# A norm product, a merge and a low part change places at the start of a convolution kernel, and idle products stand on both sides of two group sums

## The chip, the cores and the metric

The kernel runs on the 8 cores of one Trainium2 chip. Each core has its own TensorE (matrix products), VectorE, ScalarE, GpSimd and SyncE, which run side by side and meet through semaphores; profiles call them PE, DVE, ACT, POOL and SP. Each core gets one image, and all get the whole filter. The metric is the device time of the slowest core in microseconds; lower is better.

## The reference

Group norm over 32 groups of 8 channels, a 3x3 convolution with 256 input and 256 output channels, a low-rank addition to its filter, and a residual:

```python
x = x + conv(_gn(x), W0) + 2.0 * einsum('or,brhw->bohw', lora_B, conv(_gn(x), A_kern))
# x: (8, 256, 80, 80) float32; W0: (256, 256, 3, 3); rank 8
# _gn: mean and variance of each group of 8 channels over the whole image, eps 1e-5
```

## The kernel before, in words

A core's image is 256 channels by 80 by 80, held as two channel halves c = 0 and 1 of 128 partitions. The convolution is done by a transform along the rows: sums and differences of rows (`start_transform`, `end_transform`) give six "points" per tile of four output rows; each point has a filter of its own, and the products of all points are added back to output rows. Each float32 operand is split in two float16 parts, a high one (ScalarE: `round_w` for the filter, `round_hi` and `round_first_hi` for the image) and a low one (VectorE: `lo_w` for the filter, `round_lo` for the image); three passes of products (high by high, low image by high filter, high image by low filter) replace a float32 product. The work is cut into six units, two points and one image half each; unit 0 is done for c = 0 first and then for c = 1, so that the products of c = 0 can start while c = 1 is still being loaded and measured.

What happens ahead of that, in the first 47 us, is where the change lies:

- **Filter.** For each channel half five low-rank products of TensorE (line 960, four of 512 columns and one of 256, with 16 or 8 rows, float32) give the low-rank part of nine taps; VectorE adds each to the filter in `merge(n)`, n = 0 to 9 (line 556). In parallel ScalarE sums the squares of the filter as its four parts land (line 414), and TensorE adds these over the partitions in one "norm product" (line 954). From it VectorE makes one scale for the whole filter in seven small steps, `take_w_scale` (lines 688 to 704). `round_w(n)` on ScalarE (line 436) and `lo_w(n)` on VectorE (line 710) need the scale, and need the filter merged; `lo_w(n)` needs `round_w(n)`. Numbers 0 and 1 are points 0 and 5 of c = 0, numbers 2 and 3 those of c = 1.
- **Statistics.** ScalarE takes two quarters of the image (`take_stats`, lines 397 and 402), VectorE the other two in eight pieces of 400 (`take_pieces`, line 585). For c = 0 VectorE joins them (line 620), TensorE adds them over the groups with a 128 by 128 matrix of ones and zeros (line 970, two "group sums", first for mean and variance, then for the squared deviation of the means), and VectorE goes on with `neg_mean` (line 624), `var` (line 635) and `row_scale`. For c = 1 the group sums are made on VectorE alone (lines 591 to 599).
- **Idle products.** TensorE multiplies zeros (16 early ones at line 943, 12 at line 975), into a bank that nobody reads before it is overwritten.

Nothing plans the order: each engine runs its instructions in the order in which the code of its block issues them, and waits at semaphores. SyncE issues all loads at the start (low-rank factors, filter, image) and the stores at the end. In what follows "the joining" is the instruction of line 620, and "the second stretch" is the products of unit 0 for c = 1.

Of the kernel before, what the change touches and what calls it, by code (L numbers as in the profile page):

```python
# [16 lines left out]
ALU = mybir.AluOpType  # L17
# [8 lines left out]
P = 128  # L26
# [3 lines left out]
TAP_COLS = TAPS * CH  # L30
MERGES = (TAPS * TAPS + 1) // 2
# [1 line left out]
LORA_B = TAPS * TAPS * CH  # L33
NORM_BANK, NORM_COL = 4, CH

WARM_BANK, WARM_PRODUCTS, WARM_COLS = 3, 12, 256
EARLY_BANK, EARLY_PRODUCTS = 7, 16
W_PARTS = ((0, 6), (6, 9))
TILE_ROWS = 4
# [40 lines left out]
FOLDED = 2 * NC  # L80
# [5 lines left out]
PIECES = QUARTER // PIECE  # L86
# [26 lines left out]
def build(nc, x, w0t, lora_t, out):  # L113
# [3 lines left out]
    with ExitStack() as ctx:  # L117
# [172 lines left out]
        def g_tile(n):  # L290
            c, j = W_ORDER[n]
            if j in PAIR_A:
                return prod[:, c, j - 1, 0:TAP_COLS]
            kh = {0: 0, 5: 2, 3: 2, 4: 0}[j]
            return w_full[:, c, TAPS * kh:TAPS * (kh + 1), :].rearrange("p t n -> p (t n)")

        def w_part(w, n):
            c, j = W_ORDER[n]
            return w[:, c, j, :, :].rearrange("p t n -> p (t n)")
# [240 lines left out]
        def _(dve):  # L540
# [10 lines left out]
            def merge(n):  # L551

                part, delta = merge_part(n)
                dve.wait_ge(squares_ready, 2 + 2 * (n // MERGES) + (2 if n % MERGES >= 3 else 1))
                dve.wait_ge(delta_ready, n + 1)
                nc.vector.scalar_tensor_tensor(out=part, in0=delta, scalar=LORA_SCALE, in1=part,  # L556
                                               op0=ALU.mult, op1=ALU.add).then_inc(merged, 1)
# [21 lines left out]
            def take_pieces(c, which):  # L579
                for n in which:  # L580
                    q, piece = DVE_PIECES[c][n]
                    at = len(ACT_QUARTERS) + 2 * n

                    dve.wait_ge(x_loaded[c][q + (q == QUARTERS - 1 and piece >= PIECES // 2)], 16)
                    nc.vector.bn_stats(stats[:, c, at:at + 2, :].rearrange("p n k -> p (n k)"),  # L585
                                       quarter(c, q)[:, piece * PIECE:(piece + 1) * PIECE]).then_inc(pieces_ready, 1)
# [117 lines left out]
                nc.vector.tensor_scalar(w_scale[:], w_inverse[:], W_SCALE / ROOT_SHIFT, None, ALU.mult  # L704
                                        ).then_inc(w_scale_ready, 1)

            def lo_w(n):

                dve.wait_ge(whi_ready, n + 1)
                nc.vector.scalar_tensor_tensor(out=w_part(w_lo, n), in0=g_tile(n), scalar=w_scale[:],  # L710
                                               in1=w_part(w_hi, n), op0=ALU.mult, op1=ALU.subtract
                                               ).then_inc(wlo_ready, 1)

            def lo_w_pair(s):
                for n in range(2 * NC * s, 2 * NC * (s + 1)):
# [124 lines left out]
            make_group_ones()  # L840
            for n in range(MERGES + 1):
                merge(n)
            take_w_scale()
            merge(6)
            lo_w(0)
            merge(7)
            take_pieces(0, range(2))
            merge(8)
            take_pieces(0, range(2, PIECES))
            merge(9)  # L850
            take_pieces(0, range(PIECES, len(DVE_PIECES[0])))
            take_first_moments(lambda: lo_w(1), lambda: None)
            take_scale(0, lambda: centre(0, 0, 0), lambda: start_transform(0, 0, 0, 0),
                       lambda: end_transform(0, 0, 0, 0))
            start_transform(0, 0, 0, 1)
# [12 lines left out]
            start_transform(0, 1, 1)  # L868
            round_lo(0, 1, 0)
            end_transform(0, 1, 1)  # L870
            for n in range(2, FOLDED):
                lo_w(n)
            start_transform(1, 0)
            round_lo(0, 1, 1)
            end_transform(1, 0)
# [63 lines left out]
        def _(pe):  # L939
# [6 lines left out]
            for n in range(NC * MERGES):  # L946
                c, m = n // MERGES, n % MERGES
                rows, cols = (2 * RANK, 2 * CH) if m < MERGES - 1 else (RANK, CH)
                if n == MERGES + 1:

                    pe.wait_ge(merged, NORM_BANK + 1)
                    pe.wait_ge(consts_ready, CONSTS)
                    pe.wait_ge(squares_ready, 2 * NC + 2)
                    nc.tensor.matmul(ps[:, NORM_BANK, NORM_COL:NORM_COL + 2 * NC + 2], ones[:], squares[:],
                                     start=True, stop=True).then_inc(norm2_ready, 1)
                if n >= 8:

                    pe.wait_ge(merged, n - 7)
                at = 2 * m * CH + c * P
                nc.tensor.matmul(ps[:, n % 8, 0:cols], lora[0:rows, at:at + P], lora_bb[0:rows, 0:cols],  # L960
                                 start=True, stop=True).then_inc(delta_ready, 1)
# [3 lines left out]

            pe.wait_ge(groups_ready, P // 32)
            pe.wait_ge(w_scale_ready, 1)
            for n, (rows, columns) in enumerate(((turn_in[:, 0:2], slice(0, 2)), (dev_in[:, 0:1], slice(2, 3)))):
                pe.wait_ge(sums_wanted, n + 1)
                nc.tensor.matmul(ps[:, NORM_BANK, NORM_COL + columns.start:NORM_COL + columns.stop], group_ones[:], rows,  # L970
                                 start=True, stop=True).then_inc(sums_ready, 1)

            pe.wait_ge(merged, WARM_BANK + 1)
            for _ in range(WARM_PRODUCTS):
                nc.tensor.matmul(ps[:, WARM_BANK, 0:WARM_COLS], warm[:, 0:P], warm[:, P:], start=True, stop=True)

            pe.wait_ge(merged, NC * MERGES)
# [108 lines left out]
```

## Time and profile before

| | |
|---|---|
| median of 3 runs | 188.75 us (188.58 to 188.89) |
| the profiled execution's own time | 188.69 us |
| span of its slowest core (core 3) | 186.9 us; the eight cores 185.3 to 186.9 |
| outside the span | 1.8 us |
| busy in the span | PE 169.5 us (91%), DVE 166.5 (89%), ACT 83.0 (44%), POOL 3.5 (2%) |
| chain that ended last | PE 72%, DVE 15%, DMA 5% |
| chain, by line | line 986 (the products of the convolution) 70% |
| loads | 9.07 MB read, mostly in the first 33 us |

The busy shares are means over a start of some 47 us, in which loads, statistics and filter work alternate, and a long middle in which TensorE runs through. The change touches only the start, so the rows below come from there. A timeline row gives the start, the time from the first to the last instruction of the group, the engine, the line, the operation and, in brackets, how long the engine was idle just before and who released it.

### The profile page before, as it was taken

What the parts mean: (1) busy time and instruction counts of PE and PEld (TensorE: products, weight loads), DVE (VectorE), ACT (ScalarE), POOL (GpSimd) and SP (SyncE); (2) the same over time, 40 slices, a digit from 0 to 9 for tenths busy, and PEclk for the clock granted to TensorE, in tenths of its full rate; (3) what the DMA queues carried; (4) which work ended last, traced back from release to release, by engine and by line L of the source; (5) the groups of instructions that cost most, each with busy time, mean ns of one, the idle gap of its engine ahead of it and who ended that gap; (6) DMA issues with size and microseconds to landing.
All of it is one profiled execution on the core that took longest, in us unless ns stands there. A gap on an engine that the chain in (4) does not pass through costs nothing.

```text
span 186.9 us, 2353 instructions; the slowest of 8 cores (185.3 to 186.9 us)
## 1 busy us (share of the span) xinstructions
PE 169.5 (91%) x936; PEld 96.4 (52%) x936; DVE 166.5 (89%) x204; ACT 83.0 (44%) x90; POOL 3.5 (2%) x43
## 2 busy tenths in 40 slices
PE   7855917999999999999999999999999999999980
PEld 4312314455555555555555555555555555555570
DVE  3063998899999999999999999999999999999982
ACT  3838887797769564634374080014550111000000
POOL 5000001000000000000000000000000000000000
PEclk9955555699999999999999999999999999999999
DMA  3999998000000000000000000000000000664727
GB/s 74 274 293 330 325 350 290 10 0 0 2 0 0 4 0 0 0 4 0 0 0 4 0 0 2 0 4 0 0 0 0 4 0 0 260 263 182 307 107 288
DMA packets 2938, 15.76 MB, mean 84 GB/s; under 512 B 344, under 2 KB 352, under 8 KB 2528
## 3 DMA queue, kind: packets, MB, share of 16 engines
q1 hardware_dynamic: 2928, 15.62, 24.0%
q8 instruction: 7, 0.11, 0.2%
q14 instruction: 3, 0.02, 0.0%
HBM read 9.07 MB, written 6.55 MB: 84 GB/s over the span
## 4 chain that ended last, share of the span: by engine, by line
PE 72%; DVE 15%; DMA 5%; issue 2%; ACT 2%; SPq 1%; POOL 0%; DVEq 0%; POOLq 0%
PE ps L986 70%; DMA w_full<-w0t_dram 5%; DVE stats L585 4%; DVE xs L935 2%; DVE common L738 1%; DVE t_rows L754 1%; ACT w_lo L414 1%; DVE w_full L556 1%; PE ps L960 1%; DVE w_lo L710 1%; DVE xs L682 1%; ACT u L460 1%; DVE u L774 1%; SPq L307 0%; PE ps L970 0%
## 5 line engine op out<-in xcount | busy, mean ns | idle before, releaser
L986 PE MATMUL ps<-u,w_hi 128*128 128x395 f16 (+3 forms) x588 | 104.7, 333 | 1.5 <-ACT u L460 1.5
L986 PEld LDWEIGHTS ps<-u,w_hi 128*128 128x128 f16 x588 | 57.5, 99 | 44.2 <-issue 3.4
L986 PE MATMUL ps<-u,w_lo 128*128 128x395 f16 (+3 forms) x294 | 53.9, 329 | 0.0
L986 PEld LDWEIGHTS ps<-u,w_lo 128*128 128x128 f16 x294 | 28.6, 98 | 20.2
L472 ACT ACTIVATE prod<-ps,bias,evac_scale 128x800 f32<-128x800 f32 x16 | 15.5, 1013 | 28.1 <-PE ps L986 15.1
L450 ACT ACTIVATE u<-t_rows,row_scale 128x1600 f16<-128x1600 f32 (+1 forms) x12 | 18.2, 1516 | 13.2 <-DVE t_rows L764 9.6
L774 DVE SCALAR_TENSOR_TENSOR u<-t_rows,row_scale,u 128x1600 f16<-128x1600 f32 (+1 forms) x14 | 22.7, 1642 | 1.2 <-ACT u L460 0.7
L738 DVE SCALAR_TENSOR_TENSOR common<-xs 128x1600 f32<-128x1600 f32 (+2 forms) x16 | 22.5, 1403 | 0.0
L556 DVE SCALAR_TENSOR_TENSOR w_full<-ps,w_full 128x512 f32<-128x512 f32 (+1 forms) x10 | 6.0, 632 | 9.9 <-ACT w_lo L414 8.9
L960 PE MATMUL ps<-common 16*128 16x512 f32 (+1 forms) x20 | 12.9, 811 | 0.7 <-DMA common<-lora_dram 0.7
L804 DVE SCALAR_TENSOR_TENSOR xs<-prod,xs 128x800 f32<-128x800 f32 x12 | 11.2, 984 | 0.0
L470 ACT ACTIVATE prod<-ps,evac_scale 128x800 f32<-128x800 f32 x4 | 3.7, 928 | 16.3 <-PE ps L986 16.3
L836 DVE TENSOR_TENSOR xs<-prod,xs 128x1600 f32<-128x1600 f32 x6 | 10.8, 1822 | 0.1
L427 ACT ACTIVATE xs<-xs,neg_mean 128x1600 f32<-128x1600 f32 (+2 forms) x7 | 10.7, 1539 | 0.1
L935 DVE SCALAR_TENSOR_TENSOR xs<-ps,evac_scale,xs 128x400 f32<-128x400 f32 (+2 forms) x20 | 9.3, 542 | 0.6 <-PE ps L986 0.6
L960 PEld LDWEIGHTS ps<-common 16*128 16x128 f32 (+1 forms) x20 | 5.1, 262 | 6.8 <-issue 5.4
L761 DVE SCALAR_TENSOR_TENSOR t_rows<-common 128x800 f32<-128x800 f32 x8 | 7.9, 993 | 0.3
L585 DVE BATCH_NORM_STATS2 stats<-xs 128x6 f32<-128x400 f32 x16 | 8.1, 562 | 0.0
L436 ACT ACTIVATE w_hi<-w_full,w_scale 128x768 f16<-128x768 f32 x8 | 7.2, 924 | 1.8 <-DVE w_full L576 1.7
L754 DVE SCALAR_TENSOR_TENSOR t_rows<-xs,common 128x400 f32<-128x400 f32 (+2 forms) x8 | 7.9, 987 | 0.1
L925 DVE SCALAR_TENSOR_TENSOR xs<-ps,evac_scale,xs 128x800 f32<-128x800 f32 x8 | 7.8, 1045 | 0.1
L764 DVE SCALAR_TENSOR_TENSOR t_rows<-common 128x800 f32<-128x800 f32 x8 | 7.9, 985 | 0.0
(93 smaller groups left out, 99.7 us busy)
## 6 DMA issues: line engine op xcount, KB each, us to landing
xs<-x_dram SPq DMA_DIRECT2D x6, 800.0 KB, 17.8
out_dram<-xs SPq DMA_DIRECT2D x3, 1600.0 KB, 5.7
xs<-x_dram SPq DMA_DIRECT2D x4, 400.0 KB, 19.7
w_full<-w0t_dram SPq DMA_DIRECT2D x2, 768.0 KB, 7.8
out_dram<-xs SPq DMA_DIRECT2D x1, 800.0 KB, 3.6
w_full<-w0t_dram SPq DMA_DIRECT2D x2, 384.0 KB, 8.8
out_dram<-xs SPq DMA_DIRECT2D x1, 480.0 KB, 3.6
out_dram<-xs SPq DMA_DIRECT2D x1, 320.0 KB, 3.1
```

The costliest lines, as they stand in the source:

```text
L427: nc.scalar.activation(rows, rows, ACT.Identity, bias=neg_mean[:, c:c + 1]).then_inc(act_centred, 1)
L450: nc.scalar.activation(flat(u[:, s % 2, c, 0, tiles_of(g)]), flat(t_rows[:, c, tiles_of(g)]), ACT.Identity, scale=row_scale[:, c:c + 1]).t ...
L472: nc.scalar.activation(dst, src, ACT.Identity, scale=evac_scale[:, j:j + 1], bias=bias[:, SHARE_OF[j], co:co + 1]).then_inc(prod_ready, 1)
L585: nc.vector.bn_stats(stats[:, c, at:at + 2, :].rearrange("p n k -> p (n k)"), quarter(c, q)[:, piece * PIECE:(piece + 1) * PIECE]).then_in ...
L738: nc.vector.scalar_tensor_tensor(out=both_points(common[:, c, tiles], k), in0=two_rows(half, c, near, tiles, k), scalar=scalar, in1=two_ro ...
L754: nc.vector.scalar_tensor_tensor(out=both_points(t_rows[:, c, tiles], k), in0=two_rows(half, c, 0, tiles, k), scalar=A2 * B2, in1=both_poi ...
L774: nc.vector.scalar_tensor_tensor(out=flat(u[:, s % 2, c, 1, tiles_of(g)]), in0=flat(t_rows[:, c, tiles_of(g)]), scalar=row_scale[:, c:c + ...
L804: nc.vector.scalar_tensor_tensor(out=y, in0=plane(part[:, co, :]), scalar=scalar, in1=y, op0=ALU.mult, op1=ALU.add).then_inc(y_done, 1)
L836: nc.vector.tensor_tensor(y, part.rearrange("p c (t w) -> p c t w", w=W), y, ALU.add).then_inc(y_done, 1)
L935: nc.vector.scalar_tensor_tensor(out=y, in0=src, scalar=evac_scale[:, at + row:at + row + 1], in1=y, op0=ALU.mult, op1=ALU.add).then_inc(y ...
L960: nc.tensor.matmul(ps[:, n % 8, 0:cols], lora[0:rows, at:at + P], lora_bb[0:rows, 0:cols], start=True, stop=True).then_inc(delta_ready, 1)
L986: return nc.tensor.matmul(plane(ps[:, bank_of(k, co) + bank, 0:(t1 - t0) * W])[:, :, o0:o1], w[:, ci, UNITS[s][1][k], kw, co * P:(co + 1) ...
```

## The change

On TensorE the norm product moves from behind six low-rank products to behind eight, and 28 idle products are put between the last low-rank product and the first group sum; behind the second group sum stand 14 where 12 stood. On VectorE `merge(6)` moves ahead of `take_w_scale`; `merge(8)` and `merge(9)` move ahead of the first pieces of the statistics; `lo_w(1)` moves from behind the joining to between the fourth and the fifth piece; `lo_w(2)`, which stood behind the transform of c = 1, moves up and is cut in two halves of 384 columns, one behind the joining and one ahead of `var`. `lo_w(3)` stays where it was. No work is removed; 30 idle products are added and one VectorE instruction becomes two.

```diff
-WARM_BANK, WARM_PRODUCTS, WARM_COLS = 3, 12, 256
+WARM_BANK, WARM_PRODUCTS, WARM_COLS = 3, (28, 14), 256
...
-            def lo_w(n):
+            def lo_w(n, part=slice(0, TAP_COLS)):
 
                 dve.wait_ge(whi_ready, n + 1)
-                nc.vector.scalar_tensor_tensor(out=w_part(w_lo, n), in0=g_tile(n), scalar=w_scale[:],
-                                               in1=w_part(w_hi, n), op0=ALU.mult, op1=ALU.subtract
-                                               ).then_inc(wlo_ready, 1)
+                ins = nc.vector.scalar_tensor_tensor(out=w_part(w_lo, n)[:, part], in0=g_tile(n)[:, part],
+                                                     scalar=w_scale[:], in1=w_part(w_hi, n)[:, part], op0=ALU.mult,
+                                                     op1=ALU.subtract)
+                if part.stop == TAP_COLS:
+                    ins.then_inc(wlo_ready, 1)
...
+            merge(6)
             take_w_scale()
-            merge(6)
+            merge(7)
             lo_w(0)
-            merge(7)
-            take_pieces(0, range(2))
             merge(8)
-            take_pieces(0, range(2, PIECES))
             merge(9)
+            take_pieces(0, range(PIECES))
+            lo_w(1)
             take_pieces(0, range(PIECES, len(DVE_PIECES[0])))
-            take_first_moments(lambda: lo_w(1), lambda: None)
+            take_first_moments(lambda: lo_w(2, slice(0, TAP_COLS // 2)), lambda: lo_w(2, slice(TAP_COLS // 2, TAP_COLS)))
...
-            for n in range(2, FOLDED):
-                lo_w(n)
+            lo_w(3)
...
-                if n == MERGES + 1:
+                if n == 8:
 
                     pe.wait_ge(merged, NORM_BANK + 1)
...
+            pe.wait_ge(merged, WARM_BANK + 1)
+            for _ in range(WARM_PRODUCTS[0]):
+                nc.tensor.matmul(ps[:, WARM_BANK, 0:WARM_COLS], warm[:, 0:P], warm[:, P:], start=True, stop=True)
             for n, (rows, columns) in enumerate(((turn_in[:, 0:2], slice(0, 2)), (dev_in[:, 0:1], slice(2, 3)))):
...
-            pe.wait_ge(merged, WARM_BANK + 1)
-            for _ in range(WARM_PRODUCTS):
+            for _ in range(WARM_PRODUCTS[1]):
```

On TensorE, from the early idle products to the last idle products, the order was (`common` holds the low-rank factors, `squares` the sums of squares, `turn_in` and `dev_in` the inputs of the two group sums):

```order
L943 MATMUL ps<-warm 128x256 x16
L960 MATMUL ps<-common 128x512 x4
L960 MATMUL ps<-common 128x256
L960 MATMUL ps<-common 128x512
L954 MATMUL ps<-squares,ones 128x6
L960 MATMUL ps<-common 128x512 x3
L960 MATMUL ps<-common 128x256
L970 MATMUL ps<-turn_in,group_ones 128x2
L970 MATMUL ps<-dev_in,group_ones 128x1
L975 MATMUL ps<-warm 128x256 x12
```

and is now, at the same place (line numbers of the changed kernel):

```order
L944 MATMUL ps<-warm 128x256 x16
L961 MATMUL ps<-common 128x512 x4
L961 MATMUL ps<-common 128x256
L961 MATMUL ps<-common 128x512 x3
L955 MATMUL ps<-squares,ones 128x6
L961 MATMUL ps<-common 128x512
L961 MATMUL ps<-common 128x256
L971 MATMUL ps<-warm 128x256 x28
L974 MATMUL ps<-turn_in,group_ones 128x2
L974 MATMUL ps<-dev_in,group_ones 128x1
L978 MATMUL ps<-warm 128x256 x14
```

Two more low-rank products of 512 columns stand ahead of the norm product, and 28 idle products ahead of the first group sum.

On VectorE, at the steps that make the filter's scale (`w_sum` is their first), `merge(6)` has gone in front:

```order
 L556 SCALAR_TENSOR_TENSOR w_full<-ps,w_full 128x512 x4
 L556 SCALAR_TENSOR_TENSOR w_full<-ps,w_full 128x256
-L556 SCALAR_TENSOR_TENSOR w_full<-ps,w_full 128x512
+L556 SCALAR_TENSOR_TENSOR w_full<-ps,w_full 128x512 x2
 L688 TENSOR_REDUCE w_sum<-ps 128x1
 L689 TENSOR_SCALAR lora_sq<-ps 128x1
```

One addition moved from behind the seven small steps to ahead of them. On VectorE behind these steps, up to `var`, the difference is (BN_STATS are the pieces of the statistics, BN_AGGR the joining):

```order
 L710 SCALAR_TENSOR_TENSOR w_lo<-w_full,w_scale,w_hi 128x768
 L556 SCALAR_TENSOR_TENSOR w_full<-ps,w_full 128x512
-L585 BN_STATS stats<-xs 128x6 x2
-L556 SCALAR_TENSOR_TENSOR w_full<-ps,w_full 128x512
-L585 BN_STATS stats<-xs 128x6 x2
 L556 SCALAR_TENSOR_TENSOR w_full<-ps,w_full 128x256
 L585 BN_STATS stats<-xs 128x6 x4
+L710 SCALAR_TENSOR_TENSOR w_lo<-w_full,w_scale,w_hi 128x768
+L585 BN_STATS stats<-xs 128x6 x4
 L620 BN_AGGR turn_in<-stats 128x2
-L710 SCALAR_TENSOR_TENSOR w_lo<-w_full,w_scale,w_hi 128x768
+L710 SCALAR_TENSOR_TENSOR w_lo<-w_full,w_scale,w_hi 128x384
```

The additions now stand together ahead of the pieces, a whole low part stands in the middle of the pieces, and half of another behind the joining (its second half follows ahead of `var`).

## Rows read from the trace of the kernel before

**Rows 1.** Spans of two cores, from the view of all cores.

```profile
core 3: 186.9 us, clock 0.925
core 7: 186.6 us, clock 0.992
```

**Rows 2.** The chain that ended last, core 3: start us, us, what.

```profile
16.27 0.56 PE ps L954 x2
...
26.34 0.40 DVE turn_in L620
26.73 0.87 DVE w_lo L710
...
28.11 0.60 PE ps L970 x2
...
49.15 129.30 PE ps L986 x762
```

**Rows 3.** TensorE's timeline, core 3.

```profile
5.40 6.58 PE L960 MATMUL ps<-common 16*128 16x512 f32 x12 [0.69 <-DMA common<-lora_dram]
...
16.76 6.33 PE L960 MATMUL ps<-common 16*128 16x512 f32 x8
...
28.56 2.72 PE L975 MATMUL ps<-warm 128*128 128x256 f16 x12
32.42 5.95 PE L986 MATMUL ps<-u,w_hi 128*128 128x400 f16 x24 [1.15 <-ACT u L460]
...
46.84 4.52 PE L986 MATMUL ps<-u,w_hi 128*128 128x400 f16 x24 [0.33 <-ACT u L460]
```

**Rows 4.** TensorE's clock in the page: 40 slices of the span, tenths of full.

```profile
PEclk9955555699999999999999999999999999999999
```

**Rows 5.** TensorE's timeline, core 7.

```profile
5.46 9.75 PE L960 MATMUL ps<-common 16*128 16x512 f32 x12 [0.74 <-DMA common<-lora_dram]
16.19 0.56 PE L954 MATMUL ps<-squares,ones 128*128 128x6 f32 x2 [0.98 <-ACT w_lo L414]
```

**Rows 6.** Line 960 from 5 to 16 us, core 3: ns minimum/median/maximum.

```profile
L960 PE MATMUL ps<-common x12: 587/608/1056, 5.4 to 10.9; 16*128 16x512 f32 x10, 8*128 8x256 f32 x2
```

**Rows 7.** The same of core 7.

```profile
L960 PE MATMUL ps<-common x12: 629/1056/1217, 5.5 to 14.2; 16*128 16x512 f32 x10, 8*128 8x256 f32 x2
```

**Rows 8.** VectorE's timeline, core 7.

```profile
17.89 0.15 DVE L704 TENSOR_SCALAR w_scale<-w_inverse 128x1 f32<-128x1 f32 x1
18.86 0.69 DVE L556 SCALAR_TENSOR_TENSOR w_full<-ps,w_full 128x512 f32<-128x512 f32 x1 [0.82 <-PE ps L960]
19.77 1.02 DVE L710 SCALAR_TENSOR_TENSOR w_lo<-w_full,w_scale,w_hi 128x768 f16<-128x768 f32 x1 [0.22 <-ACT w_hi L436]
20.71 0.68 DVE L556 SCALAR_TENSOR_TENSOR w_full<-ps,w_full 128x512 f32<-128x512 f32 x1
21.31 1.04 DVE L585 BATCH_NORM_STATS2 stats<-xs 128x6 f32<-128x400 f32 x2
...
26.26 0.40 DVE L620 BATCH_NORM_AGGREGATE turn_in<-stats 128x2 f32<-128x54 f32 x1
```

**Rows 9.** ScalarE's timeline, core 7.

```profile
18.82 0.92 ACT L436 ACTIVATE w_hi<-w_full,w_scale 128x768 f16<-128x768 f32 x1
...
25.68 0.19 ACT L402 ACTIVATION_READ_ACCUMULATOR u<-xs,stats 128x1 f32 x1
25.77 0.92 ACT L436 ACTIVATE w_hi<-w_full,w_scale 128x768 f16<-128x768 f32 x1
```

**Rows 10.** ScalarE's timeline, core 3.

```profile
18.16 0.93 ACT L436 ACTIVATE w_hi<-w_full,w_scale 128x768 f16<-128x768 f32 x1
...
25.56 0.19 ACT L402 ACTIVATION_READ_ACCUMULATOR u<-xs,stats 128x1 f32 x1
```

**Rows 11.** TensorE's timeline, core 2.

```profile
32.50 4.23 PE L986 MATMUL ps<-u,w_hi 128*128 128x400 f16 x24 [1.15 <-ACT u L460]
...
46.91 4.52 PE L986 MATMUL ps<-u,w_hi 128*128 128x400 f16 x24 [1.48 <-ACT u L460]
```

## The prediction

> **What bounds the kernel now.** I read the chain that ended last first. Its largest piece by far is TensorE's products, 129.30 us from 49.15 on without a break [rows 2]. So the end of the kernel is the start of the second stretch plus a fixed time, and the question is what sets that start. TensorE's timeline gives it: on core 3 the stretch starts at 46.84, and TensorE had waited 0.33 us for a high part of c = 1 from ScalarE [rows 3]. So TensorE is not late; the chain of VectorE and ScalarE that produces this high part is, and backward from there the chain runs through VectorE's work to the joining at 26.34 and the norm product at 16.27 [rows 2]. On core 2, whose first stretch ran faster, the wait was 1.48 us and the second stretch started at 46.91, no earlier [rows 11].
>
> Then I compared the cores, since the slowest sets the time. The page of core 3 shows TensorE's clock at full in the first two slices, at half (1.2 GHz) from the third to the seventh, and full (2.4 GHz) from the ninth on [rows 4]. Its first six low-rank products (twelve instructions) begin at 5.40, after the early idle products, and take 6.58 us, to 11.98 [rows 3]; most instructions of 512 columns take 608 ns, the slowest 1056 [rows 6]. Core 7 runs the same twelve in 9.75 us, to 15.21, at a median of 1056 ns [rows 5, 7]: it stayed at 1.2 GHz, whatever the mean of 0.992 in its span's row says [rows 1]; durations decide. It costs core 7 nothing before, for the norm product waits until 16.19 for ScalarE's squares of the filter anyway, 0.98 us past the last of the six [rows 5].
>
> **The change, step by step, on a core like core 7.** The norm product now stands behind two more low-rank products. Their price at 1.2 GHz is in the group of eight instructions, three products of 512 columns and one of 256: 6.33 us [rows 3], so 6.33 / 3.5 = 1.81 us for 512 columns. Two are 3.62. Six end at 15.21, eight at 18.83; the norm product starts there and not at 16.19, **2.64 us later**. On core 3 eight end at 11.98 + 3.62 = 15.60, ahead of 16.27: nothing there.
>
> Behind the norm product wait VectorE's seven steps to the scale, behind these (on ScalarE) the high part of filter 0, and behind that the second statistic. The last step starts 17.89 − 16.75 = 1.14 us after the norm product's end [rows 5, 8], now at 20.53.
>
> From that step to the joining core 7 takes 26.26 − 17.89 = 8.37 us [rows 8]. Out of this go:
> - the wait for a low-rank product, 0.82 [rows 8]: both products VectorE needs next are done;
> - `merge(6)`, 0.60 from one start to the next (20.71 to 21.31) [rows 8]: it moves ahead of the steps, where VectorE stands idle for the norm product;
> - the wait for the high part of filter 0, 0.22 [rows 8], which is replaced below.
>
> Into it come:
> - `lo_w(1)`, 0.87 on the chain [rows 2], which stood behind the joining, beside the first group sum;
> - a new wait ahead of `lo_w(0)`. The scale is there 0.15 after the last step's start, ScalarE needs 0.92 for the high part [rows 8, 9], some 0.03 for the signal: 1.10. `merge(7)`, 0.69, fills until 0.84. The wait is 0.26.
>
> Reordering `merge(8)`, `merge(9)` and the pieces moves no sum. 8.37 − 0.82 − 0.60 − 0.22 + 0.87 + 0.26 = 7.86 us, so the joining starts at 20.53 + 7.86 = 28.39 and not at 26.26: **2.13 us later**. ScalarE does not bind: it was free at 18.82 and gets the scale at 20.68, so its second statistic ends at most 1.86 later than 25.87 [rows 9], at 27.73; the high part of filter 2 follows in 0.92, at 28.65, and the first half of `lo_w(2)` wants it at 28.39 + 0.40 = 28.79.
>
> The 28 idle products: one costs 2.72 / 12 = 0.227 us at 1.2 GHz [rows 3]. They start behind the norm product (0.56) and two low-rank products (1.81 + 0.90), at 22.10, and end by 28.46, ahead of the first sum, wanted at 28.79. Hidden by 0.33; each past that would cost 0.227.
>
> The two group sums are on the path, 0.60 each [rows 2]. No row has them at 2.4 GHz. If the idle products raise the clock and the sums shrink as 512 columns do (608 / 1056 [rows 6, 7]), they save 0.25 each, 0.5 in all; if not, 0. I take 0.1, near the lower end, since those rows price 512 columns and a sum has one or two. The halves of `lo_w(2)`, some 0.5 each (half of 1.02 [rows 8]), fit beside the 0.60 of a sum. `lo_w(2)` leaves its old place behind the transform of c = 1; TensorE ran there without a break [rows 2], so that gives nothing. The 14 idle products lie ahead of the first stretch, where TensorE waited 1.15 us [rows 3]; two more are 0.45: hidden. SyncE's and GpSimd's orders are the same, and no transfer moves.
>
> Behind `var` no instruction ahead of the second stretch is changed. Sum on core 7: 2.13 − 0.10 = 2.03 later. Its span goes from 186.6 [rows 1] to 188.6. Outside the span lie 188.69 − 186.9 = 1.8 us. **190.4 us**, against 188.7 in the profiled execution and 188.75 in the median of the runs.
>
> By a rule of the Trainium skill ("TensorE: Matmul & The Clock Gate", Part 1: The HAM clock gate) the window by which the gate judges runs freely and is not reset by a kernel's start, so the point of the switch varies from run to run. That would make another core the late one in another run; this trace, with one execution, shows only that the cores differ.
>
> **Rivals.**
> *No core is late.* In an execution in which all eight run the low-rank products as core 3 does, the norm product stays at 16.27 and ends at 16.83, the last step starts at 17.97, the joining at 17.97 + 7.86 = 25.83 and not at 26.34: 0.51 earlier. ScalarE's second statistic ends at 25.75 [rows 10], just in time; its high part of filter 0 starts at 18.16, as the new wait assumes. With 0 to 0.5 from the sums, and up to 0.5 lost if the last quarter of the image lands later than the pieces want it (no row shows its landing), 187.7 to 188.7; I take 188.2. For it: one core of eight was late. Against it: one is enough.
>
> *Half late.* A core whose early time at 2.4 GHz is shorter than core 3's gets its eighth product some 0.5 after 16.27; that eats the gain: 188.7, no change. It decides between these cases: every 0.1 us past 16.27 costs 0.1.
>
> *The first stretch counts.* 42 idle products may keep TensorE at 2.4 GHz for it. Core 2 runs the first 24 products in 4.23 us where core 3 needs 5.95 [rows 3, 11]. If TensorE set the start of the second stretch, that would give 1.72: 187.0. Against it stands core 2 itself, at 46.91 with a longer wait. The Trainium skill (the same page, "Why this matters for your kernels") advises keeping TensorE busy ahead of the products; by that rule this would be the gain, and core 2's row disagrees.
>
> *The idle products stand in the way.* Without a late core they end at 16.83 + 2.71 + 6.36 = 25.90 and the sum is wanted at 26.23; 0.33 is left. It decides if they start more than 0.33 later without a later joining; 0.5 past it, the time is 188.7.
>
> **How the numbers follow.** One core in eight was late; taken as a chance of 1/8 for each core, an execution has none in (7/8)^8 = 0.34, and the median of three has none in 0.27. So: no late core 0.24, half late 0.10, the first stretch counts 0.03, idle products in the way 0.04, and the forecast 0.59. The forecast's own range is 189.9 (the sums give 0.5) to 190.9 (they give nothing and the late core is one of 186.9). The range of the whole takes in the first rival: 188.1 to 190.9. About 0.2% (0.4 us) is what a measurement of this kernel can tell from no change. Faster: the first rival less a part of 0.05 that comes within it, and the third, 0.22. Same: this part, half late, and the fourth, 0.19. Slower: 0.59.
>
> **What would show it.** On at least one core the eight low-rank products take over 13 us and the norm product starts at 18 or later; there the joining comes near 28.4 and the second stretch near 48.8. On cores with fast low-rank products the norm product stays within 0.3 of before, and the joining comes 0.4 to 0.6 earlier. VectorE's wait for a low-rank product is gone, a wait of some 0.3 stands ahead of `lo_w(0)`. The second stretch starts after a wait for ScalarE on most cores. I am wrong if no core's norm product is late, or if the second stretch on a late core does not follow its joining.

## The result, and the profile after

The changed kernel takes **190.12 us** (median of 6 runs) against 188.82 us of the kernel before on the same chip; the ratio is 1.0069, 95% interval 1.0054 to 1.0084. Its profiled execution took 189.98 us, of which 1.8 lie outside the span of 188.2.

The experiments further down ran on three other chips, on which the long stretch of products from the second stretch on takes 135.9 to 144.6 us, by chip and die, where it takes 134.4 to 134.7 here; so their times are set only against the kernel before on the same chip, and what is compared across chips is the start, up to the second stretch. One of the six runs, at 215.68 us, in which two cores of one die were slowed, stands outside the ratio and the spans below; an experiment with "no interval" has too few runs free of such slowing for one.

The view of all cores, after:

```profile
core 0: 186.5 us, clock 0.935
core 1: 188.2 us, clock 0.987
core 2: 188.2 us, clock 0.987
core 3: 185.9 us, clock 0.945
core 4: 187.9 us, clock 0.988
core 5: 187.1 us, clock 0.921
core 6: 185.7 us, clock 0.945
core 7: 188.1 us, clock 0.981
```

The eight cores fall in two groups. Four end near 188, three at 185.7 to 186.5, one between. Before, core 3 had 186.9 and core 7 had 186.6 [rows 1]: one of the two is now a microsecond earlier, the other 1.5 later. The page after, of core 1, names what is new in its chain, by line (line 961 is the low-rank products, 1% of the chain before):

```profile
PE ps L989 70%; PE ps L961 9%; DVE stats L585 4%; DVE xs L936 2%; DMA common<-lora_dram 2%; DVE common L740 1%; DVE t_rows L756 1%; DVE w_lo L710 1%; DVE xs L682 1%; ACT u L460 1%; DVE u L776 1%; DVE w_full L556 1%; PE ps L974 0%; POOL common L352 0%; PE ps L955 0%
```

TensorE's timeline of core 7 after, where [rows 5] stood before:

```profile
5.57 13.16 PE L961 MATMUL ps<-common 16*128 16x512 f32 x16 [0.84 <-DMA common<-lora_dram]
18.66 0.59 PE L955 MATMUL ps<-squares,ones 128*128 128x6 f32 x2
19.18 2.92 PE L961 MATMUL ps<-common 16*128 16x512 f32 x4
22.04 5.79 PE L971 MATMUL ps<-warm 128*128 128x256 f16 x28
28.79 0.38 PE L974 MATMUL ps<-turn_in,group_ones 128*128 128x2 f32 x2 [0.97 <-DVE turn_in L620]
29.81 0.38 PE L974 MATMUL ps<-dev_in,group_ones 128*128 128x1 f32 x2 [0.64 <-DVE dev_in L631]
...
48.42 1.78 PE L989 MATMUL ps<-u,w_hi 128*128 128x400 f16 x9 [0.33 <-ACT u L460]
```

The sixteen instructions ahead of the norm product are eight low-rank products; they end at 18.73, and the norm product starts at 18.66, with no wait in brackets: it no longer waits for ScalarE, only for its turn. It was at 16.19. The idle products end at 27.83, and TensorE stands idle for 0.97 ahead of the first sum: they are not in its way. VectorE's timeline of the same core, where [rows 8] stood:

```profile
17.13 0.69 DVE L556 SCALAR_TENSOR_TENSOR w_full<-ps,w_full 128x512 f32<-128x512 f32 x1 [1.01 <-PE ps L961]
19.29 0.16 DVE L688 TENSOR_REDUCE w_sum<-ps 128x1 f32<-128x4 f32 x1 [1.47 <-PE ps L955]
...
20.38 0.15 DVE L704 TENSOR_SCALAR w_scale<-w_inverse 128x1 f32<-128x1 f32 x1
20.46 0.69 DVE L556 SCALAR_TENSOR_TENSOR w_full<-ps,w_full 128x512 f32<-128x512 f32 x1
21.54 1.02 DVE L710 SCALAR_TENSOR_TENSOR w_lo<-w_full,w_scale,w_hi 128x768 f16<-128x768 f32 x1 [0.39 <-ACT w_hi L436]
...
28.34 0.40 DVE L620 BATCH_NORM_AGGREGATE turn_in<-stats 128x2 f32<-128x54 f32 x1
...
30.23 0.22 DVE L635 TENSOR_SCALAR var<-ps,var_part 128x1 f32<-128x1 f32 x1
```

The wait for a low-rank product behind the scale is gone; `merge(6)` stands ahead of the steps, and ahead of them VectorE now waits 1.47 us for the norm product. The joining comes at 28.34 against 26.26. On a core whose low-rank products had part of their time at 2.4 GHz (core 3: a mean granted clock of 0.67 from 5.0 to 15.4 us) the picture is the other one. TensorE's timeline of core 3 after ([rows 3] before):

```profile
5.37 10.03 PE L961 MATMUL ps<-common 16*128 16x512 f32 x16 [0.65 <-DMA common<-lora_dram]
16.21 0.56 PE L955 MATMUL ps<-squares,ones 128*128 128x6 f32 x2 [0.81 <-ACT w_lo L414]
...
27.77 1.95 PE L978 MATMUL ps<-warm 128*128 128x256 f16 x14
31.64 6.29 PE L989 MATMUL ps<-u,w_hi 128*128 128x400 f16 x24 [1.93 <-ACT u L460]
...
46.07 4.18 PE L989 MATMUL ps<-u,w_hi 128*128 128x400 f16 x22
```

The norm product waits for ScalarE as before and starts at 16.21 (16.27 before), and the second stretch at 46.07 (46.84 before). So the change makes this core 0.8 us faster, and core 7 slower by 48.42 − 46.78 (before) = 1.6 us; the slowest core decides.

Which cores are late is not fixed. Spans of cores 0 to 7 in the five other runs of the changed kernel (the first is the profiled one):

```
186.5 188.2 188.2 185.9 187.9 187.1 185.7 188.1   189.98 us
188.2 188.5 185.2 187.8 187.9 186.5 186.5 188.1   190.24 us
188.0 186.4 186.4 186.6 186.4 186.5 186.0 186.8   189.82 us
188.2 186.0 186.5 188.1 187.9 186.2 188.2 188.1   190.01 us
188.2 188.5 185.7 186.8 186.2 188.4 186.1 188.1   190.27 us
```

In each run one to five cores have 187.8 or more, 19 of 40 in all. In the third run core 0 alone does, and the time is hardly better: one such core is enough. Only the first of these runs left a trace of its start, but each run lists the mean granted clock of every core: it is 0.98 or more on all 19 and at most 0.956 on the other 21, and in the traced run 0.98 is the mark of the cores whose low-rank products were all slow.

### The profile page after: what moved, and what is told of

Read it like the earlier page. It is cut to its first block, busy times and chain, and to the rows that moved or that the text cites. A ratio compares the mean times of both kernels' runs of the same rounds, so it can differ in the third digit from the quotient of the medians.

```text
span 188.2 us, 2414 instructions; the slowest of 8 cores (185.7 to 188.2 us)
## 1 busy us (share of the span) xinstructions
PE 176.6 (94%) x966; PEld 100.9 (54%) x966; DVE 166.9 (89%) x205; ACT 82.6 (44%) x90; POOL 3.7 (2%) x43
## 4 chain that ended last, share of the span: by engine, by line
PE 79%; DVE 14%; issue 2%; DMA 2%; ACT 1%; SPq 0%; POOL 0%; DVEq 0%; POOLq 0%
PE ps L989 70%; PE ps L961 9%; DVE stats L585 4%; DVE xs L936 2%; DMA common<-lora_dram 2%; DVE common L740 1%; DVE t_rows L756 1%; DVE w_lo L710 1%; DVE xs L682 1%; ACT u L460 1%; DVE u L776 1%; DVE w_full L556 1%; PE ps L974 0%; POOL common L352 0%; PE ps L955 0%
## 5 line engine op out<-in xcount | busy, mean ns | idle before, releaser
L989 PE MATMUL ps<-u,w_hi 128*128 128x395 f16 (+3 forms) x588 | 103.2, 330 | 2.7 <-ACT u L460 2.3
L989 PEld LDWEIGHTS ps<-u,w_hi 128*128 128x128 f16 x588 | 56.8, 98 | 44.6 <-ACT u L460 2.2
L450 ACT ACTIVATE u<-t_rows,row_scale 128x1600 f16<-128x1600 f32 (+1 forms) x12 | 18.1, 1516 | 12.1 <-DVE t_rows L766 9.5
L961 PE MATMUL ps<-common 16*128 16x512 f32 (+1 forms) x20 | 16.1, 987 | 0.7 <-DMA common<-lora_dram 0.7
L961 PEld LDWEIGHTS ps<-common 16*128 16x128 f32 (+1 forms) x20 | 6.3, 327 | 8.7 <-issue 7.3
L710 DVE SCALAR_TENSOR_TENSOR w_lo<-w_full,w_scale,w_hi 128x768 f16<-128x768 f32 (+1 forms) x9 | 8.0, 917 | 0.4 <-ACT w_hi L436 0.4
L763 DVE SCALAR_TENSOR_TENSOR t_rows<-common 128x800 f32<-128x800 f32 x8 | 7.9, 991 | 0.3
## 6 DMA issues: line engine op xcount, KB each, us to landing
xs<-x_dram SPq DMA_DIRECT2D x6, 800.0 KB, 16.7
```

Source lines behind the costliest of these rows:

```text
L450: nc.scalar.activation(flat(u[:, s % 2, c, 0, tiles_of(g)]), flat(t_rows[:, c, tiles_of(g)]), ACT.Identity, scale=row_scale[:, c:c + 1]).t ...
L710: ins = nc.vector.scalar_tensor_tensor(out=w_part(w_lo, n)[:, part], in0=g_tile(n)[:, part], scalar=w_scale[:], in1=w_part(w_hi, n)[:, par ...
L989: return nc.tensor.matmul(plane(ps[:, bank_of(k, co) + bank, 0:(t1 - t0) * W])[:, :, o0:o1], w[:, ci, UNITS[s][1][k], kw, co * P:(co + 1) ...
```

## The experiments

The theory: on a core that runs its low-rank products at 1.2 GHz the norm product waits its turn behind the seventh and eighth, the scale is late with it, and the joining and the second stretch follow. The rivals: the 28 idle products cost the time; the low part moved ahead of the joining costs it on every core; single cores are late for a cause of their own. "A late core" below is one whose norm product waits its turn behind low-rank products that all ran at 1.2 GHz, the lower level of the clock. The level is read there from durations, as the record of the granted clock says 1.00 on these cores against them. On core 3 before, from 16.8 to 23.0 us, the record says 0.50, and the low-rank instructions have a median of 1052 ns and a longest of 1214; on core 7 after, ahead of the norm product (ns minimum/median/maximum):

```profile
L961 PE MATMUL ps<-common x16: 629/1056/1217, 5.6 to 17.7; 16*128 16x512 f32 x14, 8*128 8x256 f32 x2
```

Of the three chips of the experiments only that of x7, x10 and x11 also ran the change itself.

**x1_norm_only** is the kernel before with only the norm product and its merges moved:

```diff
+            merge(6)
             take_w_scale()
-            merge(6)
+            merge(7)
             lo_w(0)
-            merge(7)
             take_pieces(0, range(2))
...
-                if n == MERGES + 1:
+                if n == 8:
```

> The kernel before with only the norm product behind eight low-rank products, and merge(6) and merge(7) ahead of and behind the scale as in the change; no idle product added, no low part moved. Late-norm theory: on a core whose low-rank products run at 1.2 GHz the norm product starts at 18.5 to 18.8, the joining follows at 27.5 (1.26 later than 26.26: 2.64 less 0.82, 0.60, 0.22, plus a wait of 0.26), the sums stay at 0.60, the core's span is near 188 and the time 189.6 to 190.0. On the other cores the joining is 0.4 earlier. Rival, the idle products cost the time: 188.2 to 188.8, no core late. Rival, the low part ahead of the joining costs it: 188.2 to 188.8.

TensorE's and VectorE's timelines of core 1, one of two late ones:

```profile
5.26 13.16 PE L960 MATMUL ps<-common 16*128 16x512 f32 x16 [0.54 <-DMA common<-lora_dram]
18.35 0.59 PE L954 MATMUL ps<-squares,ones 128*128 128x6 f32 x2
...
27.68 0.56 PE L970 MATMUL ps<-turn_in,group_ones 128*128 128x2 f32 x2 [5.88 <-DVE turn_in L620]
...
47.91 2.43 PE L986 MATMUL ps<-u,w_hi 128*128 128x400 f16 x11
```

```profile
20.08 0.15 DVE L704 TENSOR_SCALAR w_scale<-w_inverse 128x1 f32<-128x1 f32 x1
21.23 1.02 DVE L710 SCALAR_TENSOR_TENSOR w_lo<-w_full,w_scale,w_hi 128x768 f16<-128x768 f32 x1 [0.39 <-ACT w_hi L436]
...
27.13 0.40 DVE L620 BATCH_NORM_AGGREGATE turn_in<-stats 128x2 f32<-128x54 f32 x1
```

With no idle product added and no low part moved, cores 1 and 4 are late: norm product at 18.35 and 18.39, joining at 27.13 and 27.15, second stretch at 47.91 and 47.66. On two cores with a norm product near 16.1 (0 and 2) the joining is at 24.98 and 24.78; on the other four, where the squares, the image or ScalarE came later, it is at 25.3 to 26.6. From the last step of the scale to the joining core 1 takes 7.05 us; the prediction's sum without `lo_w(1)` has 6.99. What sets a late core apart is the norm product. The time, 199.03 us against 198.78 of the kernel before (no interval), is too unsteady on this chip to size it; the expectation lies some 1 us over the kernel before.

**x2_no_28** takes the 28 idle products out of the change:

```diff
-WARM_BANK, WARM_PRODUCTS, WARM_COLS = 3, (28, 14), 256
+WARM_BANK, WARM_PRODUCTS, WARM_COLS = 3, (0, 14), 256
```

> The change without its 28 idle products (the 14 stay). Late-norm theory: the late cores stay late, and both group sums go back to about 0.57 us from 0.38: 0.2 to 0.5 slower than the change, 190.3 to 190.7. Rival, the idle products cost the time (by standing ahead of the first sum, or by letting the clock fall ahead of the first stretch): faster than the change, 188.5 to 189.6. The low-part rival: as the late-norm theory.

TensorE's timeline of core 7:

```profile
28.98 0.56 PE L974 MATMUL ps<-turn_in,group_ones 128*128 128x2 f32 x2 [6.78 <-DVE turn_in L620]
30.18 0.58 PE L974 MATMUL ps<-dev_in,group_ones 128*128 128x1 f32 x2 [0.64 <-DVE dev_in L631]
...
48.91 1.19 PE L989 MATMUL ps<-u,w_hi 128*128 128x400 f16 x6 [1.48 <-ACT u L460]
```

The sums are back at 0.56 and 0.58 on all cores. Six cores are late, and their second stretch starts 20.5 to 20.7 us after the joining (at 48.5 to 48.9), against 20.1 to 20.3 (at 48.3 to 48.5) in the change: later without the idle products, not earlier. From the joining to `var` core 7 takes 30.80 − 28.44 = 2.36 us, in the change 30.23 − 28.34 = 1.89. The idle products do not cost the time; they give back up to 0.5. (199.57 us, before 198.78, no interval.)

**x3_low_only** is the kernel before with only the low parts moved (`lo_w` is changed as in the change, so that it can take a half):

```diff
             merge(9)
+            lo_w(1)
             take_pieces(0, range(PIECES, len(DVE_PIECES[0])))
-            take_first_moments(lambda: lo_w(1), lambda: None)
+            take_first_moments(lambda: lo_w(2, slice(0, TAP_COLS // 2)), lambda: lo_w(2, slice(TAP_COLS // 2, TAP_COLS)))
...
-            for n in range(2, FOLDED):
-                lo_w(n)
+            lo_w(3)
```

> The kernel before with only the low parts moved as in the change: lo_w(1) ahead of the last four pieces, lo_w(2) in two halves beside the sums. Late-norm theory: no norm product is late; lo_w(1) costs its 0.87 ahead of the joining, on every core, and the sums at 1.2 GHz give nothing back: 189.5 to 189.7, with all eight spans near 0.9 longer. Rival, the low part is the whole of the loss: at least 190.0. Rival, the idle products: 188.6 to 188.9.

VectorE's timeline of core 1:

```profile
17.50 0.15 DVE L704 TENSOR_SCALAR w_scale<-w_inverse 128x1 f32<-128x1 f32 x1
18.47 0.69 DVE L556 SCALAR_TENSOR_TENSOR w_full<-ps,w_full 128x512 f32<-128x512 f32 x1 [0.82 <-PE ps L962]
...
23.78 1.01 DVE L710 SCALAR_TENSOR_TENSOR w_lo<-w_full,w_scale,w_hi 128x768 f16<-128x768 f32 x1
...
26.80 0.40 DVE L620 BATCH_NORM_AGGREGATE turn_in<-stats 128x2 f32<-128x54 f32 x1
```

From the last step to the joining it is 9.30 us, against 8.37 in the kernel before on core 7: `lo_w(1)` costs 0.93 there, where 0.87 was reckoned, and the wait of 0.82 that the norm product's move takes away is still there. On the four cores with slow low-rank products the norm product stays at 15.3 to 16.7, and cores 3 and 7 of these take the same 9.3 us as the fast ones; cores 0 and 2 took 9.9 and 10.3, as their first image quarter landed late for ScalarE. So the low part is a real cost, and on every core: by itself it puts the second stretch at 47.3 to 49.0 here. In the change, what the norm product's move takes away (the wait, and `merge(6)` put into idle time) pays for it, as on core 3, which is faster with it than before; on a late core it is a good 0.9 of the 2.1 us at the joining, and x1's late cores, without it, reach the joining some 1.0 earlier than those of the change (27.13 and 27.15 against 28.12 to 28.34). The time (199.74 us, before 198.78) has no interval.

**x4_no_early** takes the early idle products out of the change, **x4b_before_no_early** out of the kernel before, with the same edit:

```diff
-EARLY_BANK, EARLY_PRODUCTS = 7, 16
+EARLY_BANK, EARLY_PRODUCTS = 7, 0
```

> The change without the 16 early idle products, so that no core has TensorE at 2.4 GHz for its low-rank products. Late-norm theory: on all eight cores the low-rank products take 13.1 to 13.2 us, the norm product starts at 18.3 to 18.7 and the joining lies near 28.2; spans 186.5 (a core whose loads land early) to 188.4, the time 189.9 to 190.4, as the change, whose slowest core is late already. Rival, another cause makes single cores late: some cores keep a norm product near 16.3 and a joining near 26.

> The kernel before without the 16 early idle products: all eight cores run the low-rank products at 1.2 GHz. Late-norm theory: six products end at 15.0 to 15.6, ahead of the squares on nearly all cores, so the norm product stays at 15.4 to 16.6, the joining near 26.3, and the time is that of the kernel before within 0.3 us. Rival, slow low-rank products cost time by themselves, wherever the norm product stands: 1 us or more slower than before, as the change without its early products is.

TensorE's timeline of core 6 of the first, and of the second:

```profile
5.53 13.13 PE L961 MATMUL ps<-common 16*128 16x512 f32 x16 [5.53 <-DMA common<-lora_dram]
18.59 0.59 PE L955 MATMUL ps<-squares,ones 128*128 128x6 f32 x2
```

```profile
5.34 9.72 PE L960 MATMUL ps<-common 16*128 16x512 f32 x12 [5.34 <-DMA common<-lora_dram]
15.76 0.57 PE L954 MATMUL ps<-squares,ones 128*128 128x6 f32 x2 [0.70 <-ACT w_lo L414]
```

This is the sharpest pair. Without early idle products all eight cores run the low-rank products at 1.2 GHz. In the change all eight are then late: norm product at 18.4 to 19.1, joining at 28.1 to 28.8, second stretch at 48.2 to 48.7 (49.5 on core 7, whose factors landed some 0.4 later and whose first 24 products of the convolution took 6.86 us, so that TensorE came to the second stretch without a wait). The time, 199.82 us against 198.78 of the kernel before, has no interval. In the kernel before none is: six products end at 15.1 to 15.3, the norm product starts at 15.1 to 16.6, the joining lies at 25.1 to 27.1, the second stretch at 46.4 to 47.6, and the time is 195.22 us against 195.30 (no interval; another chip than x4's). Slow low-rank products cost much only in the kernel that puts the norm product behind eight of them.

**x5_behind_seven** halves the dose in the change:

```diff
-                if n == 8:
+                if n == 7:
```

> The change with the norm product behind seven low-rank products and not eight. Late-norm theory: on a core with all low-rank products at 1.2 GHz the norm product starts near 17.0 (half of the delay: 1.81 less), the joining near 27.4, the second stretch near 47.5, against 48.3 to 48.5 in the change; the time is half way, some 0.7 us under the change and 0.5 over the kernel before. On the other cores nothing changes against the change (second stretch 45.9 to 46.5). Rival, a fixed cost of the reordered VectorE work: as slow as the change.

TensorE's timeline of core 5, one of three late ones:

```profile
5.48 11.46 PE L961 MATMUL ps<-common 16*128 16x512 f32 x14 [0.76 <-DMA common<-lora_dram]
16.87 0.59 PE L955 MATMUL ps<-squares,ones 128*128 128x6 f32 x2
...
47.42 2.82 PE L989 MATMUL ps<-u,w_hi 128*128 128x400 f16 x14 [0.38 <-ACT u L460]
```

The three late cores have the norm product at 16.7 to 16.95, the joining at 27.2 to 27.5 and the second stretch at 47.3 to 47.7, half way, as expected. The norm product is some 1.7 earlier than in the change and the joining only some 0.9, as VectorE waits again for the product that now stands behind the norm product (0.67 us on core 5). The other five came later than expected, with the second stretch at 46.5 to 47.0 and not 45.9 to 46.5. The time missed: 0.5 us over the kernel before was expected, and 194.93 against 195.30 came (no interval). On this chip the long stretch takes 136.9 us on the die of two of the late cores (4 and 5) and 140.1 to 140.5 on cores 0 to 3, so those two cannot set the time, and it doesn't size the dose; the trace does.

**x6_old_order_14_idle** keeps the old order and adds idle products around the sums, with `lo_w(1)` in halves beside them:

```diff
-WARM_BANK, WARM_PRODUCTS, WARM_COLS = 3, 12, 256
+WARM_BANK, WARM_PRODUCTS, WARM_COLS = 3, (14, 14), 256
...
-            take_first_moments(lambda: lo_w(1), lambda: None)
+            take_first_moments(lambda: lo_w(1, slice(0, TAP_COLS // 2)), lambda: lo_w(1, slice(TAP_COLS // 2, TAP_COLS)))
```

> The order of before (norm product behind six, all low parts where they stood) with 14 idle products ahead of the first sum and 14 behind the second, and lo_w(1) in two halves beside the two sums. Late-norm theory: no late core; the joining as before, the sums 0.38 on the cores whose clock has risen by then and 0.57 on the rest, so 0 to 0.5 earlier at var, and the slowest core at 0 to 0.3 us under the kernel before. Rival, idle products ahead of the sums cost time: slower than before.

TensorE's timeline of core 2 and of core 6:

```profile
23.25 3.17 PE L972 MATMUL ps<-warm 128*128 128x256 f16 x14
27.02 0.58 PE L975 MATMUL ps<-turn_in,group_ones 128*128 128x2 f32 x2 [0.60 <-DVE turn_in L620]
```

```profile
23.11 3.17 PE L972 MATMUL ps<-warm 128*128 128x256 f16 x14
27.21 0.38 PE L975 MATMUL ps<-turn_in,group_ones 128*128 128x2 f32 x2 [0.94 <-DVE turn_in L620]
```

The same products in front, and on four cores the sums take 0.38, on four 0.58. No norm product is late, and no idle product shows as a cost. The slowest core decides, and the ratio is 0.999 (0.9956 to 1.0023): no change that can be told from none.

**x9_seven_low_parts_late**, and the same kernel once more as **x11_seven_low_parts_late_again**, keep what helped in the change and take the low parts out of the way of the joining. Against the change:

```diff
-WARM_BANK, WARM_PRODUCTS, WARM_COLS = 3, (28, 14), 256
+WARM_BANK, WARM_PRODUCTS, WARM_COLS = 3, (18, 14), 256
...
-            lo_w(0)
+            take_pieces(0, range(2))
             merge(8)
+            take_pieces(0, range(2, PIECES))
             merge(9)
-            take_pieces(0, range(PIECES))
-            lo_w(1)
             take_pieces(0, range(PIECES, len(DVE_PIECES[0])))
-            take_first_moments(lambda: lo_w(2, slice(0, TAP_COLS // 2)), lambda: lo_w(2, slice(TAP_COLS // 2, TAP_COLS)))
+            take_first_moments(lambda: lo_w(0, slice(0, TAP_COLS // 2)), lambda: lo_w(0, slice(TAP_COLS // 2, TAP_COLS)))
...
             end_transform(0, 0, 0, 1)
+            lo_w(1)
             round_lo(0, 0, 0)
...
-            lo_w(3)
+            for n in range(2, FOLDED):
+                lo_w(n)
...
-                if n == 8:
+                if n == 7:
```

> Norm product behind seven, 18 and 14 idle products, lo_w(0) in halves beside the sums, lo_w(1) ahead of the first low part of the image, lo_w(2) and lo_w(3) where they stood before. Late-norm theory: on late cores the norm product is 0.8 late, but 1.9 us of low parts are gone from ahead of the joining, which then waits for ScalarE's second statistic at 25.9; the sums give 0 to 0.5, lo_w(1) takes 0.3 back: 0 to 0.6 us under the kernel before. Rival, a fixed cost of the reordered VectorE work: slower than before.

> The kernel x9 once more (norm product behind seven, 18 and 14 idle products, lo_w(0) beside the sums, lo_w(1) ahead of the first low part of the image). Late-norm theory: the joining near 26 on all cores, set by ScalarE's statistic and the image's landing; 0 to 0.6 us under the kernel before. Rival: within 0.2% of before, the 0.5% of x9 was chance.

VectorE's timeline of core 1 of x11, a late core:

```profile
23.88 2.01 DVE L585 BATCH_NORM_STATS2 stats<-xs 128x6 f32<-128x400 f32 x4 [0.68 <-DMA xs<-x_dram]
25.99 0.40 DVE L620 BATCH_NORM_AGGREGATE turn_in<-stats 128x2 f32<-128x54 f32 x1
```

The last pieces wait 0.68 us for the image to land; the joining is at 25.99 on a core with all low-rank products at 1.2 GHz. Over the eight cores of both runs it lies at 24.7 to 26.6. The ratio to the kernel before is 0.9952 (0.9909 to 0.9995) on one chip and 0.996 (0.9913 to 1.0008) on the next. One interval ends just under 1, the other just over: it may be some 0.4% faster, but that is not settled.

**x7_six_low_parts_late** is x9 with the norm product back behind six, `merge(6)` behind the scale and 14 idle products ahead of the first sum.

> As x9, but with the norm product behind six low-rank products, as before, merge(6) behind the scale, and 14 idle products ahead of the first sum. Late-norm theory: no core late at all; merges wait for low-rank products at 1.2 GHz instead, the joining near 25.9 to 26.3; 0 to 0.5 us under the kernel before and within 0.3 of x9. Rival, the norm product's early place on fast cores is what helps x9: 0.3 or more slower than x9.

The latest second stretch starts at 46.97 in it and in x11; the ratio is 1.0018 (0.997 to 1.0065). The intervals overlap, so whether x9's place of the norm product helps stays open.

**x10_change_again** is the change itself, on the chip of x7 and x11.

> The changed kernel itself once more, for a second look at which cores are late and to stand on one chip beside the next two. Late-norm theory: again at least one core with all low-rank products at 1.2 GHz, not always the same ones; on each the norm product near 18.5, the joining near 28.2, the second stretch near 48.4; the time 0.5% to 0.9% over the kernel before. Rival, single cores are late for a cause of their own: cores 1, 2, 4 and 7 again and no others.

The ratio is 1.0078 (1.0036 to 1.012). The late cores are 2, 3, 4 and 6 this time, with the norm product at 18.5, the joining at 28.2 and the second stretch at 48.3 to 48.5; core 7, late in the first trace, is not:

```profile
5.75 10.20 PE L961 MATMUL ps<-common 16*128 16x512 f32 x16 [1.03 <-DMA common<-lora_dram]
16.20 0.56 PE L955 MATMUL ps<-squares,ones 128*128 128x6 f32 x2 [0.25 <-ACT w_lo L414]
```

Lateness belongs to the clock of that execution, not to the core; on the first chip, too, the long spans change cores from run to run.

## Why the prediction was right, and where it was not

- **The norm product 2.64 us later on a late core.** 18.66 − 16.19 = 2.47 on core 7: the mechanism is right, the size 0.17 too high. Two low-rank products at 1.2 GHz cost 13.16 − 9.75 = 3.41 us together, not 3.62.
- **7.86 us from the last step to the joining.** 28.34 − 20.38 = 7.96: right but for 0.10. The new wait ahead of `lo_w(0)` is 0.39 and not 0.26. x1 (without `lo_w(1)`: 7.05 us) and x3 (with it alone: 9.30) bear out the terms.
- **The joining at 28.39.** 28.34; the two errors above have opposite signs, so that it is this close is partly luck.
- **The sums.** This term was mis-sized: 0.1 was taken, out of 0 to 0.5. The idle products did raise the clock in time on most cores, and from the joining to `var` core 7 took 1.89 us and not 26.26 to 28.66 = 2.40: it gave 0.5, the upper end. Cores 1, 2 and 4 had the first sum at 0.38 and the second at 0.48 to 0.57, and from the joining to `var` took 2.0 to 2.1. x2, at 2.36 without the 28 idle products, shows that they give it. So the second stretch of core 7 starts at 48.42 and not near 48.8. From `var` to the second stretch it takes 18.19 us, 18.12 before: nothing changed there, as the prediction had it.
- **The time.** 190.4 was forecast, 190.12 came in the median and 189.98 in the profiled execution; the span of core 7 is 188.1 and not 188.6. The 0.4 of the sums is most of this.
- **How many cores are late.** One in eight was taken from one trace. After, 19 of 40 spans are long, and every run has one. Over the eleven traces of kernels with the 16 early idle products 42 of 88 cores ran all the low-rank products ahead of the norm product at 1.2 GHz: about one in two; the trace before, with core 7 alone, was the exception. The chance given to "no late core", 0.24, was far too high. The Trainium skill ("TensorE: Matmul & The Clock Gate", Part 1: The HAM clock gate) says that the point of the switch varies from run to run because the gate's window is not reset by a kernel's start; the traces agree that it varies, with cores 1, 2, 4 and 7 late in this one and 2, 3, 4 and 6 in that of x10, and none of them shows the window.
- **Rival, no core is late.** It holds in part on cores that are not late. Core 3's joining moved from 26.34 to 26.05, 0.29 earlier and not 0.51, and its second stretch from 46.84 to 46.07, 0.8 earlier; core 6's by 0.07 and 0.55; core 0's joining stayed at 25.88 and its second stretch came 0.15 later. The term that the rival had wrong is the wait ahead of `lo_w(0)`, 0.56, 1.28 and 1.29 us on these three and not 0.26: on cores 0 and 6 the scale was there at 17.2, but ScalarE was busy with its first statistic until 18.1. So the sign that the joining comes 0.4 to 0.6 earlier there did not show. None of the five runs had eight such cores.
- **Rival, the first stretch counts.** Not in the way it was put: core 1 ran its first 24 products of the convolution in 4.23 us, at 2.4 GHz, and its second stretch waited 1.49 us for ScalarE all the same, to 48.46:

```profile
34.03 4.23 PE L989 MATMUL ps<-u,w_hi 128*128 128x400 f16 x24 [0.81 <-ACT u L460]
...
48.46 4.52 PE L989 MATMUL ps<-u,w_hi 128*128 128x400 f16 x24 [1.49 <-ACT u L460]
```

The Trainium skill's advice to keep TensorE busy ahead of its products (the same page, "Why this matters for your kernels") is obeyed there, and the 4.23 us gain nothing for the second stretch, which waits for another engine; what the idle products gained lies in the two sums. A slow first stretch does count, which the prediction left out: where the first 24 products took 6.7 to 6.9 us, TensorE came to the second stretch without a wait and set its start (core 5 after, at 47.50; core 7 of x4, at 49.46). So the sign of a wait for ScalarE ahead of the second stretch showed on four cores after, the late ones, and not on most.
- **Rival, half late.** Core 5 has it: its norm product is at 17.14 (16.39 before), its joining 0.49 later than before and `var` 0.19 later. Its second stretch, at 47.50, is 0.5 later than its 46.97 before, mostly as its first 24 products took 6.74 us where they took 4.23. The rival's rule, with the norm product 0.87 past 16.27, gives 0.36 at the joining.
- **Rival, the idle products stand in the way.** Not seen: 0.97 us idle ahead of the first sum on core 7, 2.42 on core 3.

Not tried: a kernel that holds the low-rank products at 2.4 GHz on all cores; why one core's early idle products raise its clock in time for them and another's don't is open, beyond that it changes from run to run. The low part was not taken out of the change by itself with the norm product left behind eight; x1 comes nearest, without the idle products.

## What to carry to other kernels

A step that others wait for should not queue behind work of an engine whose clock may be low at that point: price the work ahead of it at the low clock, on every core, and not only in the trace of the slowest one. Look at one core's durations against another's for the same line; a cost that is hidden before a change (here 0.98 us of slack on core 7) can be what the change uncovers. Where the slowest of several cores sets the time, a gain on half of them and a loss on the others is a loss.

## What the runs showed of the hardware that was not expected

The group sums, products of one or two columns, also take less at 2.4 GHz: 0.38 us a pair (core 3 after, granted clock 1.00 from 26.4 to 27.7 us) and not 0.56 to 0.59 (core 0 after, 0.50 from 26.3 to 28.4). And on core 3 TensorE ran the 14 idle products behind the sums mostly at 2.4 GHz (1.95 us, 3.15 on core 1 at a granted clock of 0.50), stood idle for 1.93 us, and ran the first 24 products of the convolution in 6.29 us, more than the 5.95 before; the granted clock was 0.84 from 27.7 to 29.7 us and 0.50 from 29.7 to 34.0: the clock gained ahead of the sums was gone again for the first stretch. And low-rank products, of 16 rows in float32, did not raise the clock by themselves: without early idle products (x4) they ran on all eight cores for 13.13 us (13.14 on one) at slow durations, a median of 1052 to 1056 ns.
